# Causal attention on one core: the chunks for the row maxima are dealt out to the steps by a table

## The chip, the core and the metric

The kernel runs on one core of a Trainium2 chip. A core has TensorE (PE, matrix products), VectorE (DVE), ScalarE (ACT), GpSimd (POOL) and SyncE (SP), which issues most of the DMAs. Each runs its own list of instructions in order, and they meet only at semaphores. The metric is the time of one execution on the device in microseconds (us), as the median of several runs.

## What is computed

The reference is one block of a transformer: adaptive layer norm, causal attention with rotary position codes, a second attention over the batches' positions, a mixture of eight experts, and norms. The change touches the first attention alone. Cut to that:

```python
B, T, D, N_HEADS = 4, 1024, 256, 16             # head size 16
h = _layernorm(x) * (1 + ca) + sa
q = rope(heads(h @ W_q.T + b_q)); k = rope(heads(h @ W_k.T + b_k)); v = heads(h @ W_v.T + b_v)
scores = einsum('bhtd,bhsd->bhts', q, k)
probs = softmax((scores + causal_mask) / sqrt(16))
out = einsum('bhts,bhsd->bhtd', probs, v)       # then W_o, the gate and the residual
```

## The kernel before

**Rounds, groups, steps.** `one_round` is written out four times, once for each batch. A round goes through 4 groups of 4 heads (g = 0 to 3), each of 12 steps, and then 3 pieces that finish the batch. Such a pair (g, s) is a place. A step is one block of 128 keys against up to 512 queries: `STEP` lists steps 0 to 3 for the first half of the queries and 4 to 11 for the second. Masking leaves columns out, so a step has 512, 384, 256, 128, then five times 512, and 384, 256, 128 columns of queries for each head. For each step PE makes the scores of four heads in two halves (`scores_for_exp`, L692, with the mask added by L690 on diagonal blocks), ACT takes Exp of each half (L895), and PE multiplies the probabilities of the step before by the values (`weigh_values`, L708). There are two score buffers, one for each half, so PE waits for ACT's Exp of the step before.

**Row maxima.** Softmax needs the maximum of each row before the scores can be used. So the scores are computed twice. The first time is well ahead, in 48 chunks a group (`CHUNK`: 12 a head, 128 to 512 keys wide). PE writes a chunk into one of two banks of `bank_ps` (`score_chunk`, L666, or L605 in a form of four narrow products, for the chunk between the two halves of `weigh_values`), and DVE takes its row maximum (`chunk_maximum`: L992 where the diagonal needs a mask, L996 where it doesn't). PE may write a bank only after DVE has read the chunk of two turns before.

**What the steps of a group carry.** Besides the scores of group g, its steps carry chunks of group g + 1 and, from step 8 on (`EARLY_STEP`), the first 16 of group g + 2. Group 3 carries those of the next batch's group 0. In a step the chunks are spread: one before the scores, one after each half, one after each half of `weigh_values`, and what is left at the end of the step. `chunks_at` says how many stand at a place: 4 in most of them, 4 or 5 in group 3, none in the first step of group 0 and 4 or 5 after it.

**From the maxima to the next group.** After the chunks of step 7 DVE combines them (`group_maxima`, L1002). PE transposes the result in step 8 (L676). After the chunks of step 9 DVE splits it into three bf16 parts (`split_maxima`, L1011, L1012, L1015, L1016). SP moves these into three rows of the queries' operand with three DMAs (L429). PE waits for them ahead of the first scores of the next group.

**Work of the next batch.** In the first three batches group 0 and 1 also carry the next batch's projections (`project`, L640 and L647), which use the same two banks. They stand at steps 6 to 11 of group 0 and 0 to 7 of group 1. DVE normalises the next input in steps 4 and 5 of group 0 (`norm`, L955), after the step's chunks, and shuffles for the rotation in steps 1, 3, 5 and 7 of group 1 (L960). GpSimd rotates and splits q and k in group 1 and early group 2 (L512, L515, L520, L524, L529). ACT takes some of these splits too.

Where `divide_output` runs, DVE does L1021 and L1022, after the chunks of steps 2 and 7.

## Time and profile before

| | us |
|---|---|
| median of 3 runs | 1338.27 (1337.97 to 1342.16) |
| the profiled execution | 1332.88 |
| its span, first to last instruction | 1331.1 |
| PE busy | 1003.5 (75%) |
| DVE busy | 784.3 (59%) |
| ACT busy | 564.2 (42%) |
| GpSimd busy | 333.9 (25%) |

The first attention, with its four batches, runs from about 190 to 865 us of the span. What follows it, the second attention and the experts, is not touched by the change. PE's busy share includes time in which a product has been issued and is still in the array, so it overstates PE's load. The useful unit is a step: the window from a step's first Exp (L895) to the next step's first Exp.

### The profile page before, as it was taken

The page shows a single profiled execution, that of the slowest core. Times are in us where ns is not written, and L with a number is a line of the kernel's source. Part 1 is how long each engine was busy: PE and PEld are TensorE (multiplying, and loading weights), DVE is VectorE, ACT ScalarE, POOL GpSimd, SP SyncE. Part 2 cuts the span into 40 slices and gives each one's busy share as a digit, 9 for nine tenths or more (in the row PEclk, how much of TensorE's full clock was granted, in tenths as well). Part 3 has the DMA queues.
Part 4 walks back from the last instruction along what each step waited for, and adds up shares of the span by engine and source line. Part 5 has one row for each costly group of instructions (what it writes and reads, how often), then busy time and mean ns, then how long its engine had stood idle before and what let it go on. Part 6 is the DMA issues. An engine that isn't in the chain of part 4 may idle for free. (4 is left out here: it accounts for less than half of the span.)

```text
span 1331.1 us, 21593 instructions
## 1 busy us (share of the span) xinstructions
PE 1003.5 (75%) x8303; PEld 603.4 (45%) x8303; DVE 784.3 (59%) x2238; ACT 564.2 (42%) x1017; POOL 333.9 (25%) x194
## 2 busy tenths in 40 slices
PE   2596979979889889898798899928998988604600
PEld 0385844444444444444444444514666666503600
DVE  2281747676775777675767788024676654510287
ACT  0220025456444556354564455714665555301122
POOL 1351001660014630216600110021110000068174
PEclk8797979989999989999999999968999998656955
DMA  4939791027570059150175600053103000173534
GB/s 139 338 129 250 178 138 43 1 73 112 58 119 31 1 131 109 54 96 1 73 111 58 116 2 3 2 145 122 31 18 143 1 1 1 23 142 116 169 114 125
DMA packets 95367, 117.08 MB, mean 88 GB/s; under 512 B 11727, under 2 KB 73000, under 8 KB 95137
## 3 DMA queue, kind: packets, MB, share of 16 engines
q1 hardware_dynamic: 85760, 103.32, 35.5%
q0 software_dynamic: 3072, 6.07, 1.6%
q10 hardware_dynamic: 6432, 6.30, 1.5%
q8 instruction: 66, 1.08, 0.4%
q14 instruction: 37, 0.30, 0.1%
HBM read 81.92 MB, written 35.68 MB: 88 GB/s over the span
## 5 line engine op out<-in xcount | busy, mean ns | idle before, releaser
L895 ACT ACTIVATE pt<-st_ps 128x1024 f32<-128x1024 f32 (+3 forms) x384 | 295.9, 809 | 228.4 <-PE st_ps L692 219.7
L992 DVE CUSTOM_DVE_ANT_0 junk<-bank_ps,tri 128x128 bf16<-128x128 f32 (+3 forms) x512 | 245.2, 487 | 108.3 <-PE bank_ps L666 81.4
L666 PE MATMUL bank_ps<-ks,qs 96*128 96x512 bf16 (+3 forms) x619 | 202.4, 334 | 69.4 <-DVE mp L996 35.7
L996 DVE TENSOR_REDUCE mp<-bank_ps 128x1 f32<-128x512 f32 x256 | 176.6, 690 | 81.1 <-PE bank_ps L666 69.3
L692 PE MATMUL st_ps<-qs,ks 99*128 99x512 bf16 (+3 forms) x768 | 202.8, 331 | 0.9 <-ACT pt L895 0.7
L708 PE MATMUL o_ps<-pt,vp 128*17 128x256 f32 (+3 forms) x3072 | 186.6, 334 | 0.1
L666 PEld LDWEIGHTS bank_ps<-ks,qs 96*128 96x128 bf16 x619 | 65.5, 106 | 174.7 <-DVE mp L996 76.0
L690 PE MATMUL st_ps<-after,ident 128*128 128x128 bf16 x512 | 104.6, 225 | 11.5 <-ACT pt L895 10.6
L708 PEld LDWEIGHTS o_ps<-pt,vp 128*17 128x17 f32 x3072 | 69.3, 98 | 73.0 <-issue 35.3
L564 POOL TENSOR_TENSOR xn<-xn,sw 128x512 f32<-128x512 f32 x16 | 20.2, 1265 | 300.6 <-DVEq L1038 300.6
L692 PEld LDWEIGHTS st_ps<-qs,ks 99*128 99x128 bf16 x768 | 75.3, 100 | 41.2 <-ACT pt L895 2.6
L690 PEld LDWEIGHTS st_ps<-after,ident 128*128 128x128 bf16 x512 | 50.4, 100 | 34.4 <-ACT pt L895 18.5
L640 PE MATMUL bank_ps<-ht,wqk 128*128 128x512 f32 x128 | 61.0, 608 | 2.1 <-DVE mp L996 2.0
L1289 PE MATMUL b_a_ps<-b_h_t,b_w_in 128*128 128x512 f32 x128 | 60.1, 614 | 1.6 <-ACT b_q L1409 0.9
L1497 POOL TENSOR_TENSOR b_hb<-b_h,b_bias_out 128x1024 f32<-128x1024 f32 x8 | 18.8, 2354 | 168.5 <-DVE y_all L1580 131.7
L1791 POOL DMA_INDIRECT slots_in<-y_all,e_to_i x32 | 31.4, 980 | 97.2 <-DVEq L1870 87.8
L512 POOL TENSOR_TENSOR sw<-qk,sin 128x1024 f32<-128x1024 f32 x16 | 37.6, 2355 | 66.1 <-ACT qk L851 59.1
L605 PE MATMUL bank_ps<-ks,qs 96*32 96x512 bf16 (+2 forms) x596 | 54.2, 345 | 0.0
L1884 DVE TENSOR_TENSOR e_res<-e_p_ps,held_b_sb 128x512 f32<-128x512 f32 x16 | 11.1, 691 | 72.2 <-PE e_p_ps L1728 72.2
L1433 ACT ACTIVATE b_pr<-b_s_ps,b_negm 128x128 f32<-128x128 f32 x128 | 45.2, 368 | 16.2 <-DVE b_negm L1564 16.1
L851 ACT ACTIVATE qk<-bank_ps,bqk 128x512 f32<-128x512 f32 x32 | 22.0, 687 | 66.0 <-PE bank_ps L640 66.0
L1719 PE MATMUL e_t_ps<-held_ident,e_rows 128*128 128x128 f32 x64 | 9.9, 310 | 52.5 <-DMA e_rows<-slots_in 52.5
(219 smaller groups left out, 1760.4 us busy)
## 6 DMA issues: line engine op xcount, KB each, us to landing
qk_scratch<-part SPq DMA_DIRECT2D x16, 768.0 KB, 3.8
qs<-qk_scratch SPq DMA_DIRECT2D x96, 128.0 KB, 9.4
ks<-qk_scratch SPq DMA_DIRECT2D x96, 128.0 KB, 9.6
xn<-in_x SPq DMA_DIRECT2D x6, 1024.0 KB, 6.5
pt<-in_w_t SPq DMA_DIRECT2D x5, 1024.0 KB, 14.0
xb<-in_x SPq DMA_DIRECT2D x4, 1024.0 KB, 10.9
x<-xn SPq DMA_DIRECT2D x4, 1024.0 KB, 5.4
b_x<-x SPq DMA_DIRECT2D x32, 128.0 KB, 2.7
```

What stands on the lines that cost most here:

```text
L512: nc.gpsimd.tensor_tensor(sw[:, s % 2, :], qk[:, s, :], sin[:], ALU.mult).then_inc(t2_ready, 1)
L605: last = nc.tensor.matmul(out[part], lhs_t[:, part], rhs, start=start, stop=stop, skip_group_check=True)
L640: last = nc.tensor.matmul(bank, wqk[:, k, s * P:(s + 1) * P], ht[:, k, half * HALF:(half + 1) * HALF], start=(k == 0), stop=(k == KC - 1))
L666: last = nc.tensor.matmul(bank, queries, ks[g][0:SROWS, j, k0:k0 + keys], start=True, stop=True)
L690: nc.tensor.matmul(st_ps[:, h, i, off:off + P], ident16[:], after16[:], start=True, stop=False, skip_group_check=True)
L692: last = nc.tensor.matmul(st_ps[:, h, i, off:HALF], ks[g][0:SROWS + MROWS, j, kb * P:(kb + 1) * P], qs[g][0:SROWS + MROWS, j, qh * HALF + ...
L708: last = nc.tensor.matmul(o_ps[32 * j:32 * j + DH + 1, lo:hi], vp[:, kb, J * g + j, :], pt[:, s % PT_BUFS, j, lo:hi], start=(kb == 0 and p ...
L895: nc.scalar.activation(pt[:, s % PT_BUFS, 2 * h:2 * h + 2, off:HALF], st_ps[:, h, :, off:HALF], ACT.Exp, scale=DH ** -0.5).then_inc(exp_do ...
L992: ins = nc.vector.tensor_tensor_reduce(out=junk[:, turn % 2, 0:keys], in0=bank_ps[:, turn % 2, 0:keys], in1=tri[:, HALF - keys:HALF], scal ...
L996: ins = nc.vector.tensor_reduce(mp[:, row, 1:2], bank_ps[:, turn % 2, 0:keys], AX.X, ALU.max)
L1289: last = nc.tensor.matmul(a_ps[:, m, :], w_in[:, k, first:first + P], h_t[:, k, :], start=(k == 0), stop=(k == KC - 1))
L1433: nc.scalar.activation(pr[k % 3][:, a, :], s_ps[:, a // 2, (a % 2) * P:(a % 2 + 1) * P], ACT.Exp, bias=negm[k % 2][:, a:a + 1], accum_out= ...
```

## The change

A table `SHARE` gives the number of chunks at each step of each group. Groups 1 and 2 get 5, 4, 3, 2, 4, 5, 4, 5, 6, 5, 3, 2 in place of twelve times 4. Group 0 gets 5, 4, 3, 2, 3, 3, 6, 6, 6, 5, 3, 2 in place of 0, 4, 5, 4, 5, 4, 5, 5, 4, 4, 4, 4. Group 3 gets 5, 5, 3, 2, 6, 6, 6, 6, 5, 4, 4, 4 in place of 4, 5, 5, 5, 5, 4, 5, 5, 5, 5, 4, 4. The three last pieces keep 2, 3, 3. The chunks' order, their total and everything else stay. In the last batch only groups 0, 1 and steps 0 to 7 of group 2 have chunks, before and after.

```diff
+SHARE = {0: (5, 4, 3, 2, 3, 3, 6, 6, 6, 5, 3, 2), G - 1: (5, 5, 3, 2, 6, 6, 6, 6, 5, 4, 4, 4), G: (2, 3, 3)}
+for _g in range(1, G - 1):
+    SHARE[_g] = (5, 4, 3, 2, 4, 5, 4, 5, 6, 5, 3, 2)
+
+
 def chunks_at(place, last):
 
     g, s = place
     if g >= G - 1 and last:
         return []
+    first = sum(SHARE[g][:s])
     if g == G:
-        return [(G + 1, ch) for ch in range(*((8, 10), (10, 13), (13, 16))[s])]
-    if g == G - 1 and s >= 10:
-        return [(G + 1, ch) for ch in range(4 * s - 40, 4 * s - 36)]
-    if g == G - 1:
-        return [(G, ch) for ch in range(CHUNKS * s // 10, CHUNKS * (s + 1) // 10)]
-    if g == 0 and s < EARLY_STEP:
-        rest, steps = CHUNKS - EARLY, EARLY_STEP - 1
-        return [(1, ch) for ch in range(EARLY + rest * max(s - 1, 0) // steps, EARLY + rest * s // steps)]
-    if s < EARLY_STEP:
-        return [(g + 1, ch) for ch in range(EARLY + 4 * s, EARLY + 4 * s + 4)]
-    return [(g + 2, ch) for ch in range(4 * (s - EARLY_STEP), 4 * (s - EARLY_STEP) + 4)] if g + 2 < G else []
+        return [(G + 1, EARLY // 2 + first + n) for n in range(SHARE[g][s])]
+    here = CHUNKS if g == G - 1 else CHUNKS - EARLY
+    if first < here:
+        return [(g + 1, CHUNKS - here + first + n) for n in range(SHARE[g][s])]
+    return [(g + 2, first - here + n) for n in range(SHARE[g][s])] if g != G - 2 else []
```

How this moves instructions is shown at two places. The first is PE in step 3 of group 2. `st_ps<-qs2,ks2` are the scores of group 2, `bank_ps<-ks3,qs3` chunks of group 3, `o_ps` the values. From the second chunk of the step on, before:

```order
L666 MATMUL bank_ps<-ks3,qs3 128x128
L690 MATMUL st_ps<-after16,ident16 128x128
L692 MATMUL st_ps<-qs2,ks2 128x128
L690 MATMUL st_ps<-after16,ident16 128x128
L692 MATMUL st_ps<-qs2,ks2 128x128
L666 MATMUL bank_ps<-ks3,qs3 128x512
L708 MATMUL o_ps<-pt,vp 17x128 x4
L605 MATMUL bank_ps<-ks3,qs3 32x256 x4
L708 MATMUL o_ps<-pt,vp 17x128 x4
```

And of the change, from the same second chunk on:

```order
L666 MATMUL bank_ps<-ks3,qs3 128x128
L690 MATMUL st_ps<-after16,ident16 128x128
L692 MATMUL st_ps<-qs2,ks2 128x128
L690 MATMUL st_ps<-after16,ident16 128x128
L692 MATMUL st_ps<-qs2,ks2 128x128
L708 MATMUL o_ps<-pt,vp 17x128 x8
```

The third and the fourth chunk of the step are gone from it; they now stand in step 4.

The second place is DVE in step 9 of group 1, where the maxima of group 2 are split. The `junk` and `mp` rows are chunk maxima of group 3. Before, from the third chunk of the step on:

```order
L996 TENSOR_REDUCE mp<-bank_ps 128x1
L992 ISA junk,mp<-bank_ps,tri 128x256
L992 ISA mp 128x1
L1011 CAST mpart<-misc_ps 32x128
L1012 TENSOR_TENSOR mres<-misc_ps,mpart 32x128
L1015 CAST mpart<-mres 32x128
L1016 TENSOR_TENSOR mpart<-mres,mpart 32x128
```

And of the change, from the same chunk on:

```order
L996 TENSOR_REDUCE mp<-bank_ps 128x1
L992 ISA junk,mp<-bank_ps,tri 128x256
L992 ISA mp 128x1
L996 TENSOR_REDUCE mp<-bank_ps 128x1
L992 ISA junk,mp<-bank_ps,tri 128x384
L992 ISA mp 128x1
L996 TENSOR_REDUCE mp<-bank_ps 128x1
L1011 CAST mpart<-misc_ps 32x128
L1012 TENSOR_TENSOR mres<-misc_ps,mpart 32x128
L1015 CAST mpart<-mres 32x128
L1016 TENSOR_TENSOR mpart<-mres,mpart 32x128
```

Three chunks that stood behind the split now stand ahead of it. The same holds in group 0.

## Rows read from the trace of the kernel before

**Rows 1.** The page: busy time of the engines, and two costliest groups of instructions.
```profile
PE 1003.5 (75%) x8303; PEld 603.4 (45%) x8303; DVE 784.3 (59%) x2238; ACT 564.2 (42%) x1017; POOL 333.9 (25%) x194
...
L895 ACT ACTIVATE pt<-st_ps 128x1024 f32<-128x1024 f32 (+3 forms) x384 | 295.9, 809 | 228.4 <-PE st_ps L692 219.7
```

**Rows 2.** Busy time by window; last batch, steps without chunks: start:end, length, engines, PE clock.
```profile
core 0: us, PE busy (x) PEld busy (x) DVE busy (x) ACT busy (x) POOL busy (x), PEclk, DMA share, GB/s
837.15:853.69 16.54, 14.75 (x169) 6.59 (x168) 1.36 (x4) 13.72 (x18) 0.00 (x0) 1.00 0.00 1
843.25:844.58 1.33, 1.33 (x23) 0.66 (x20) 0.00 (x0) 0.66 (x2) 0.00 (x0) 1.00 0.00 0
829.67:837.15 7.48, 7.47 (x114) 3.96 (x113) 1.36 (x6) 5.19 (x8) 0.00 (x0) 1.00 0.02 6
```

**Rows 3.** Windows of group 1, last batch: steps 0-7; 3; 4; 8-11.
```profile
775.08:796.74 21.66, 19.89 (x223) 9.72 (x221) 17.71 (x56) 13.87 (x19) 0.00 (x0) 1.00 0.01 2
782.72:785.86 3.14, 2.26 (x31) 1.16 (x29) 2.72 (x8) 0.70 (x2) 0.00 (x0) 1.00 0.00 0
785.86:788.16 2.30, 2.08 (x29) 0.81 (x28) 2.18 (x8) 2.30 (x3) 0.00 (x0) 1.00 0.00 0
796.74:808.07 11.33, 10.43 (x144) 5.52 (x142) 10.05 (x35) 5.30 (x8) 0.00 (x0) 1.00 0.02 4
```

**Rows 4.** Windows of group 3, first batch: steps 0-7; 2-3; 4-7.
```profile
324.05:347.31 23.26, 21.58 (x229) 9.82 (x227) 20.01 (x66) 14.05 (x18) 0.00 (x0) 1.00 1.08 122
329.51:335.19 5.68, 4.93 (x62) 2.14 (x60) 5.19 (x19) 1.87 (x4) 0.00 (x0) 1.00 1.08 123
335.19:347.31 12.12, 11.63 (x119) 5.02 (x120) 10.29 (x35) 8.34 (x9) 0.00 (x0) 1.00 1.08 124
```

**Rows 5.** Timeline of DVE, last batch: end of the split, groups 0, 1, 2.
```profile
769.63 0.28 DVE L1016 TENSOR_TENSOR mpart<-mres,mpart 32x128 bf16<-32x128 f32 x1
...
802.62 0.28 DVE L1016 TENSOR_TENSOR mpart<-mres,mpart 32x128 bf16<-32x128 f32 x1
...
832.25 0.28 DVE L1016 TENSOR_TENSOR mpart<-mres,mpart 32x128 bf16<-32x128 f32 x1
```

**Rows 6.** The tile mpart: the DMAs of L429, from issue to landing.
```profile
DMA to landing us min/median/max: 1.8/1.9/3.2
```

**Rows 7.** Window of group 0, last batch: steps 0-5.
```profile
741.74:757.03 15.29, 13.90 (x157) 6.32 (x156) 12.02 (x40) 9.62 (x13) 0.00 (x0) 1.00 1.02 162
```

**Rows 8.** Windows, second batch: group 0 steps 0-3, 4-5, 6-11; group 1 steps 0-7, 8-11.
```profile
375.73:385.39 9.66, 8.69 (x101) 4.18 (x100) 7.35 (x25) 5.26 (x9) 0.00 (x0) 1.00 1.01 243
385.39:393.83 8.44, 6.49 (x64) 2.81 (x63) 7.30 (x24) 5.81 (x7) 0.00 (x0) 1.00 1.08 120
393.83:422.50 28.67, 27.26 (x233) 12.54 (x232) 16.29 (x52) 14.04 (x20) 5.27 (x3) 1.00 0.28 56
422.50:459.76 37.26, 33.94 (x268) 17.67 (x268) 24.52 (x66) 19.34 (x25) 27.67 (x12) 1.00 0.00 1
459.76:478.14 18.38, 13.07 (x144) 6.71 (x142) 14.69 (x37) 9.07 (x12) 14.76 (x7) 0.81 0.24 88
```

**Rows 9.** Groups of instructions by line and form: the normalisation on DVE.
```profile
L955 DVE TENSOR_SCALAR xn<-xb,stat 128x256 f32<-128x256 f32 x32 | 11.0, 408 | 0.1
```

**Rows 10.** Timeline of DVE, second batch, group 1: the split and what follows it.
```profile
466.55 1.70 DVE L1015 CAST mpart<-mres 32x128 bf16<-32x128 f32 x1
468.29 2.11 DVE L1016 TENSOR_TENSOR mpart<-mres,mpart 32x128 bf16<-32x128 f32 x1
470.33 0.67 DVE L996 TENSOR_REDUCE mp<-bank_ps 128x1 f32<-128x512 f32 x1
```

**Rows 11.** Timeline of GpSimd over the same stretch.
```profile
466.04 2.14 POOL L529 TENSOR_TENSOR part<-qk,part 128x1024 bf16<-128x1024 f32 x1
468.12 2.13 POOL L524 TENSOR_TENSOR qk<-qk,part 128x1024 f32<-128x1024 f32 x1
470.20 2.19 POOL L529 TENSOR_TENSOR part<-qk,part 128x1024 bf16<-128x1024 f32 x1
```

## The prediction

> **What bounds the kernel now.** I read the page first, then the windows of single steps, then the timelines around one place that looked wrong.
>
> The page [rows 1] names no engine that is always busy: PE 75%, DVE 59%, ACT 42%. It does show a ring: ACT's Exp (L895) idles 228 us, 220 of them for PE's score products, and PE's and DVE's own rows name each other. So I cut the attention of the first part into steps. A step's window runs from its first Exp to the next step's first Exp.
>
> Steps without chunks give the floor. In the last batch, steps 0 to 7 of group 3 take 16.54 us and steps 8 to 11 of group 2 take 7.48 us; step 3 alone takes 1.33 us [rows 2]. The same steps with four chunks each, in group 1 of that batch, take 21.66 and 11.33 us [rows 3]. The price of four chunks is very uneven: step 3 goes from 1.33 to 3.14 us, while step 4 stays at 2.30 us, where ACT is busy throughout (2.30 of 2.30). In step 3 ACT is busy 0.70 us and DVE 2.72 of 3.14: there DVE's maxima set the end.
>
> How fast can DVE take chunks? In the first batch, group 3 packs 38 chunks into steps 0 to 7 in 23.26 us [rows 4]. DVE is busy 20.01 of them; less two divisions of 0.67 us (an estimate from L1021 and L1022, which the kernel runs there), that is 0.58 us a chunk. This is DVE's pace with its two banks, short waits included. It also prices a chunk that is added where there is room: 38 chunks cost only 1.60 us more than the 32 of [rows 3], so 0.27 us each.
>
> So the change trades chunks that cost about 0.6 to 0.8 us (step 3) for chunks that cost 0.27 to 0.58 us.
>
> **Groups 1 and 2, steps 0 to 7, where no projection runs** (group 2 in four batches, group 1 in the last). There are 32 chunks before and after; they go from 4 each to 5, 4, 3, 2, 4, 5, 4, 5. Step 3 with two chunks needs 2 x 0.58 = 1.16 us of DVE, below its floor of 1.33, so I take 1.5 us in place of 3.14: -1.6. Step 2 loses one chunk: -0.3. Steps 0, 5 and 7 gain one each: 3 x 0.27 = +0.8. The sum is -1.1 us. The bounds: 3 x 0.58 = +1.7 and nothing for step 2 gives +0.1; additions at nothing and step 3 at its floor give -2.1.
> Group 2 has no chunks in its last four steps, so nothing follows that could take this back: 4 x -1.1 = **-4.4 us**.
>
> **Last batch, steps 8 to 11 of groups 0 and 1.** Here the split of the maxima (L1011 to L1016) comes after step 9's chunks, and its result must go through three DMAs (L429) before the next group's first scores. Step 8 and 9 now hold 11 chunks instead of 8, so DVE reaches the split 3 x 0.58 = 1.74 us later. From the split's end to the next group's first Exp there are 808.07 - 802.90 = 5.17 us before the change, filled with eight chunks; five remain. How far can this shrink? In group 2, where DVE has nothing to do then, it is still 837.15 - 832.53 = 4.62 us [rows 5]: the DMAs land 1.9 us after their issue [rows 6], and they are issued one after the other. So only 0.55 us come back, and steps 8 to 11 get 1.2 us longer. Group 1 of the last batch: -1.1 + 1.2 = **+0.1 us**.
> Group 0 of the last batch: steps 0 to 5 take 15.29 us [rows 7] with 22 chunks, none in step 0. Now there are 20, five of them in step 0: 20 x 0.58 = 11.6, and about 1.2 us of idle DVE in steps 3 to 5 (an estimate from the floor, since 2, 3 and 3 chunks fill 1.2 to 1.7 us of steps of 1.5 to 2.3): 12.8 us, -2.5. Ahead of the split stand 23 chunks in place of 18 from step 6 on. Before, 12.88 us passed from 757.03 to the split's end at 769.91 [rows 5]; five more are 2.9 us, of which 0.6 fit into present waits: +2.3. Then the 0.55 again: **-0.75 us**.
>
> **First three batches, group 0.** Steps 0 to 3 take 9.66 us [rows 8] with 13 chunks. Now 14, five of them in step 0, which had none; step 3 has two. I take -1.2 (bounds 0 and -2). Steps 4 and 5 take 8.44 us with DVE busy 7.30: nine chunks and the normalisation of the next batch (L955, eight of 0.41 us [rows 9]). With six chunks, 3 x 0.58 = -1.7. Steps 6 to 11 take 28.67 us with 26 chunks beside eight projections; 28 now, 2 x 0.27 to 2 x 0.58, +0.9. Sum -2.0, three times: **-6.1 us**.
>
> **First three batches, group 1, steps 0 to 7.** 37.26 us [rows 8] with a projection in each. PE is busy 33.94 of them and DVE 24.52, so PE sets most ends and a moved chunk changes little: -0.5 to -1 in step 3, +0.3 each in steps 0, 5 and 7. I take **0** (bounds -1 and +1 for each batch).
>
> **First three batches, the split of group 1.** This is the place that looked wrong. Steps 8 to 11 take 18.38 us, 7 us more than in the last batch [rows 3, 8], at a granted clock of 0.81. On DVE two tiny operations of the split take 1.70 and 2.11 us [rows 10]; in the last batch the second takes 0.28 [rows 5]. GpSimd runs one operation of 2.1 us after another meanwhile [rows 11], and both DVE operations end within 0.2 us of the end of one of these: the first at 468.25 (468.18), the second at 470.40 (470.25). The Trainium skill, page "SBUF — State Buffer", section "Who interferes with whom", says that DVE and GpSimd share a pair of SBUF ports, and that whichever instruction starts first holds it to its end. The trace agrees.
> The change puts three chunks (512, 384 and 512 columns) ahead of this split. At DVE's pace that is 1.8 us, so the first blocked operation starts at about 468.35, just behind the end of the GpSimd operation at 468.12 to 468.18. It then waits for the next one (470.25), and its follower for the one after (472.4). DVE is free at 472.5 and not at 470.33: +2.1. Behind it five chunks stand in place of eight, which now run at PE's low clock; I give 1.3 us back. **+0.8 us each, +2.4**. Were the stall a thing of the moment and not tied to GpSimd's row of operations, it would be gone 1.8 us later: DVE free at 468.9, -2.7 each and a sum of -19.6. By the rule of the Trainium skill on that page it can't be avoided while GpSimd has work, and the sum stays as below.
>
> **First three batches, group 3.** 48 chunks go from 4 or 5 each to 5, 5, 3, 2, 6, 6, 6, 6, 5, 4. Steps 2 and 3 take 5.68 us with ten chunks, steps 4 to 7 12.12 us with 19 [rows 4]. Five chunks in steps 2 and 3: 2.9 + 0.67 for a division = 3.6, -2.1. 24 chunks in steps 4 to 7: 24 x 0.58 = 13.9, +1.8; step 0 +0.2. **-0.3 us** for all three.
>
> **What is free.** The chunk at a step's fourth slot is issued as four narrow products (L605); there are 26 of them in a batch, not 40, since small steps don't reach that slot. PE's order loses rows, but they ran side by side. Queues: SP, ACT and GpSimd keep their order; only what they wait for moves. Behind DVE's longer step 8 stand PE's transposes of the maxima (L676), which need only group_maxima of step 7, ahead of these chunks.
>
> **Sum.** -4.4 + 0.1 - 0.75 - 6.1 + 0 + 2.4 - 0.3 = -9.1 us. The profiled execution took 1332.88 us (span 1331.1 and 1.8 around it), 5.4 us below the median of the three runs, 1338.27. The program around the first part is untouched, so I take the difference over: 1323.8 for such an execution, **1329.2 us** for the median.
>
> **Rivals.**
> *No change.* DVE's pace holds everywhere, and an added chunk costs 0.58 and not 0.27. For it: DVE is busy 27.8 of 33 us in group 1 of the last batch. Against it: [rows 4]. Price: 15 additions in groups 1 and 2 x 0.31 = 4.7, the late steps of group 0 +0.9, group 1 beside the projections at its bound, +3: together 8.6. Time 1337.8.
> *Slower.* The delayed split decides. Three chunks ahead of it cost 1.8 us in each of the three groups, both blocked operations wait for a whole GpSimd operation, and nothing comes back behind them, as PE starts again at the low clock: +2.5 each and not +0.8, so +5.1 against my sum. It needs the first rival's price of chunks too to end above the time before; then 1337.8 + 5.1 = 1342.9. It turns to slower once the stalls' 7.5 us exceed what steps 2 and 3 give. A GpSimd operation that waits for ACT in a longer step would shorten it.
> *Larger gain.* The first blocked operation starts 0.25 us earlier than I think, before 468.12, and waits for the same GpSimd operation as now. DVE is then free at 470.3 as before, with three chunks fewer behind it: -1.3 each in place of +0.8, -6.3. Time 1322.9. By the port rule of the Trainium skill ("SBUF — State Buffer", section "Who interferes with whom") who started first decides, so this would be all or nothing at each of the three places.
> That the change does not do what it says is excluded by the order of the instructions: the counts in each step are as written.
>
> **How the numbers follow.** Forecast 0.50 (1324 to 1335), larger gain 0.17, no change 0.20, slower 0.13. The forecast's own bounds, from the sums above, are about -15 and +1. A measurement of this kernel can tell about 0.3%, 4 us, from no change; faster means below 1334.3. Of the forecast 0.47 lies there, and nearly all of the larger gain, 0.17, and 0.02 of no change: 0.66. Within: 0.22. Slower: 0.12. The range of 1319 to 1341 leaves out some 0.06 on either side.
>
> **What would show it.** Step 3 of group 2 at 1.4 to 1.6 us in every batch, and group 2's steps 0 to 7 at 20.5. Steps 4 and 5 of group 0 at 6.7 in the first three batches. L1015 and L1016 together at 3.5 to 4 us in group 1 there, 1.8 to 2.2 us later against the GpSimd operations than now. In the last batch 4.6 us from the split's end to the next group. It would be wrong if group 3's four steps of six chunks took over 14.5 us, or if the split's stall went away or came up in another group.

## The result, and the profile after

| | before | changed |
|---|---|---|
| median, first comparison | 1339.12 us (13 runs) | 1345.54 us (13 runs, 1341.02 to 1352.24) |
| ratio of the two, 95% interval | | 1.0052, 1.0032 to 1.0071 |
| the same kernels on another chip | 1337.32 (18 runs) | 1344.48 (7 runs), ratio 1.0050, 1.0029 to 1.0071 |
| span of the profiled execution | 1331.1 | 1347.0 |

The change makes the kernel slower by 0.5%. The forecast of 1329.2 had the wrong sign, and its range ended at 1341. The page of the changed kernel, which answers to [rows 1]:

```profile
span 1347.0 us, 21269 instructions
...
PE 1014.4 (75%) x8141; PEld 605.8 (45%) x8141; DVE 780.2 (58%) x2238; ACT 564.8 (42%) x1017; POOL 334.0 (25%) x194
...
L895 ACT ACTIVATE pt<-st_ps 128x1024 f32<-128x1024 f32 (+3 forms) x384 | 296.3, 809 | 231.8 <-PE st_ps L692 222.3
```

ACT does the same work and waits 3.4 us more for the scores. PE's busy time grows by 11 us though it has fewer instructions; its mean granted clock went from 0.895 to 0.891. The first attention can be cut out by its first and last Exp. Before, then changed (columns as in [rows 2]):

```profile
190.03:862.57 672.54, 595.15 (x6004) 301.38 (x6005) 459.48 (x1384) 364.20 (x489) 176.95 (x84) 0.98 0.36 61
```
```profile
189.88:872.79 682.91, 601.99 (x5837) 300.38 (x5838) 452.19 (x1376) 364.69 (x489) 177.21 (x84) 0.97 0.35 60
```

It takes 10.4 us more. The program behind it takes 5.7 us more, with the same instructions. That second part says little of the change: a kernel with the very instructions of before (`e0_same`, below) has 475.1 us there, where before has 468.5 and the changed kernel 474.2.

Now the stretches of the last batch. First group 2, steps 0 to 7 and step 3; then group 1, steps 0 to 7 and 8 to 11, and of these steps 8 and 10 alone; then group 0, steps 0 to 5 and 6 to 11:

```profile
819.07:839.89 20.82, 19.80 (x215) 9.38 (x213) 16.91 (x53) 13.98 (x18) 0.00 (x0) 1.00 0.01 2
827.06:828.66 1.60, 1.60 (x25) 0.87 (x23) 1.23 (x4) 0.65 (x2) 0.00 (x0) 1.00 0.04 10
...
784.78:805.87 21.09, 20.05 (x215) 9.32 (x213) 17.19 (x55) 13.98 (x18) 0.00 (x0) 1.00 0.01 2
805.87:819.07 13.20, 11.04 (x138) 5.56 (x137) 10.34 (x36) 5.41 (x9) 0.00 (x0) 1.00 0.02 4
805.87:810.58 4.71, 3.79 (x37) 1.72 (x36) 3.86 (x14) 1.94 (x3) 0.00 (x0) 1.00 0.00 0
813.47:816.85 3.38, 2.23 (x29) 1.28 (x30) 2.50 (x11) 1.20 (x3) 0.00 (x0) 1.00 0.03 5
...
750.49:764.09 13.60, 12.81 (x142) 5.95 (x140) 10.68 (x34) 9.56 (x13) 0.00 (x0) 1.00 1.05 174
764.09:784.78 20.69, 17.75 (x202) 8.61 (x200) 16.67 (x54) 9.29 (x12) 5.26 (x2) 1.00 0.37 74
```

Before, for the first two and the last of these, where [rows 3] and [rows 7] have no counterpart:

```profile
808.07:829.67 21.60, 19.83 (x221) 9.55 (x219) 17.65 (x56) 13.87 (x18) 0.00 (x0) 1.00 0.01 2
815.71:818.86 3.15, 2.27 (x31) 1.17 (x29) 2.73 (x8) 0.71 (x3) 0.00 (x0) 1.00 0.00 0
...
757.03:775.08 18.05, 16.85 (x206) 8.38 (x205) 15.76 (x53) 9.18 (x13) 5.26 (x2) 1.00 0.37 78
```

Step 3 does what was forecast: 1.60 us for 3.15. Steps 0 to 7 as a whole give 0.8 us in group 2 and 0.6 in group 1 [rows 3]. But steps 8 to 11 of group 1 take 13.20 us for 11.33 [rows 3], and steps 6 to 11 of group 0 take 20.69 for 18.05, more than the 1.7 that steps 0 to 5 give [rows 7].

The second batch, group 0 in steps 6 to 11, and group 1 in steps 0 to 7 and 8 to 11, answers to [rows 8]:

```profile
395.71:426.81 31.10, 28.35 (x229) 12.89 (x230) 17.13 (x54) 14.09 (x20) 5.26 (x3) 1.00 0.20 47
426.81:464.47 37.66, 34.10 (x261) 17.28 (x261) 24.04 (x65) 19.41 (x25) 27.73 (x12) 1.00 0.00 1
464.47:484.28 19.81, 14.56 (x138) 6.85 (x137) 13.43 (x37) 9.18 (x12) 13.98 (x7) 0.74 0.21 75
```

These stretches are 2.4, 0.4 and 1.4 us longer. To compare all 192 steps, I took each step's length from Exp to Exp in both traces. Summed over the four batches, against before:

| group | forecast | first trace | second trace (`e17_after_again`) |
|---|---|---|---|
| 0 | -6.9 | +3.5 | +1.3 |
| 1 | +2.5 | +7.3 | +8.1 |
| 2 | -4.4 | -1.4 | -2.4 |
| 3 | -0.3 | +1.0 | +1.3 |
| sum | -9.1 | +10.4 | +8.3 |

The two traces agree to 0.05 us in most steps. They differ in ten, by up to 2 us. Step 8 of group 1 is +2.7, +2.8 and +1.4 us in the first three batches of the one and +2.7, +1.4 and +1.4 of the other, and step 10 of the second batch differs by as much the other way (-0.9 and +0.5). In the last batch, step 11 of group 1 is -0.4 in the one and +0.8 in the other.

**What happens in step 8.** PE in group 1 of the second batch. The one wait on PE's timeline between 464.4 and 467, with the reason in brackets, and four windows that make up this step:

```profile
466.75 0.50 PE L666 MATMUL bank_ps<-ks,qs 96*128 96x384 bf16 x1 [1.56 <-DVE mp L992]
```
```profile
464.47:466.40 1.93, 0.72 (x5) 0.26 (x3) 1.74 (x4) 1.93 (x3) 0.00 (x0) 1.00 0.00 0
466.40:468.40 2.00, 1.65 (x13) 0.60 (x17) 1.21 (x7) 0.95 (x2) 1.74 (x1) 0.51 0.00 0
468.40:470.40 2.00, 1.79 (x15) 0.41 (x7) 1.04 (x3) 0.00 (x0) 2.00 (x2) 0.64 0.03 8
470.40:471.74 1.34, 0.94 (x8) 0.67 (x9) 1.06 (x4) 0.00 (x1) 1.34 (x2) 1.00 0.00 0
```

The same place before:

```profile
461.71 0.34 PE L666 MATMUL bank_ps<-ks,qs 96*128 96x384 bf16 x1 [1.39 <-DVE mp L992]
```

DVE ends step 7 there: a division, the shuffle (L960, 1.30 us) and the maxima (L1002), and PE waits for a bank. The wait was 1.39 us before, and the clock stayed at 1.00 (2.4 GHz). With a fifth chunk in step 7 it is 1.56, and the granted clock fell to 0.51 (about the lower level, 1.2 GHz), just when six chunks stood ahead. The same 384-column product took 0.50 us in place of 0.34. The step takes 7.27 us; in the third batch, after a wait of 1.57 us without a fall, it takes 5.87, and before 4.48. So the fall costs 1.4 us in this step.

Over the group it costs less. Behind step 8 comes the split, whose operations wait for GpSimd [rows 10, 11]. The windows of steps 8 and 10 of the second batch, and PE's wait in step 10, in the first trace, with the fall, and then in the second trace of the same kernel (`e17_after_again`), without it:

```profile
464.47:471.74 7.27, 5.09 (x37) 1.94 (x36) 5.05 (x16) 2.88 (x4) 5.08 (x3) 0.77 0.01 2
474.63:480.93 6.30, 3.33 (x28) 1.64 (x29) 4.51 (x12) 2.14 (x4) 4.86 (x3) 0.66 0.10 32
478.17 0.39 PE L666 MATMUL bank_ps<-ks,qs 96*128 96x256 bf16 x1 [2.92 <-DVE mp L992]
```
```profile
460.66:466.53 5.87, 3.79 (x37) 1.71 (x36) 5.05 (x16) 2.88 (x3) 3.67 (x2) 1.00 0.01 3
469.43:477.13 7.70, 3.33 (x28) 1.64 (x29) 5.91 (x11) 2.13 (x3) 6.26 (x3) 0.66 0.08 26
474.37 0.39 PE L666 MATMUL bank_ps<-ks,qs 96*128 96x256 bf16 x1 [4.33 <-DVE mp L992]
```

Step 10 gives the 1.4 us back, as PE waits 1.4 us less there, and steps 8 to 11 differ by 0.4 us in all (19.81 and 19.40). So in the changed kernel the fall is a small part of the loss. The pile of chunks in step 8, 1.39 us without a fall, is the larger one.

Over all twenty traces of this study the fall goes with the longer wait. In thirteen of them step 7 of group 1 has four chunks, and PE waits 1.39 to 1.42 us in step 8 of the first three batches: one fall of the clock in 39. In seven it has five, and PE waits 1.56 to 1.60 us: eleven falls in 21, each of which lengthens step 8 by 1.3 to 1.8 us. No kernel here moves the fifth chunk of step 7 alone, so that this chunk and its wait bring the fall is argued from these counts and not shown.

### The profile page after: what moved, and what is told of

It is laid out like the page before. It is cut to its first block and busy times, and to the rows that moved or that the text cites. A ratio compares the mean times of both kernels' runs of the same rounds, so it can differ in the third digit from the quotient of the medians.

```text
span 1347.0 us, 21269 instructions
## 1 busy us (share of the span) xinstructions
PE 1014.4 (75%) x8141; PEld 605.8 (45%) x8141; DVE 780.2 (58%) x2238; ACT 564.8 (42%) x1017; POOL 334.0 (25%) x194
## 3 DMA queue, kind: packets, MB, share of 16 engines
q8 instruction: 65, 1.06, 0.4%
## 5 line engine op out<-in xcount | busy, mean ns | idle before, releaser
L666 PE MATMUL bank_ps<-ks,qs 96*128 96x512 bf16 (+3 forms) x673 | 219.3, 336 | 73.8 <-DVE mp L992 30.0
L708 PE MATMUL o_ps<-pt,vp 128*17 128x256 f32 (+3 forms) x3072 | 181.2, 339 | 0.1
L666 PEld LDWEIGHTS bank_ps<-ks,qs 96*128 96x128 bf16 x673 | 70.4, 105 | 201.0 <-DVE mp L992 64.5
L1804 POOL DMA_INDIRECT e_got<-slots_out,e_from_i x32 | 34.4, 1076 | 39.5 <-DVEq L1891 28.9
```

Of the source, the lines that this page charges most:

```text
L666: last = nc.tensor.matmul(bank, queries, ks[g][0:SROWS, j, k0:k0 + keys], start=True, stop=True)
L708: last = nc.tensor.matmul(o_ps[32 * j:32 * j + DH + 1, lo:hi], vp[:, kb, J * g + j, :], pt[:, s % PT_BUFS, j, lo:hi], start=(kb == 0 and p ...
L1804: nc.gpsimd.indirect_dma_start(out=got[:, t, :], out_offset=None, in_=slots_out, in_offset=bass.IndirectOffsetOnAxis(ap=frm_i[:, t:t + 1], ...
```

## The experiments

All counts below are of steps 0 to 11. `old` means the counts of before, written as a table; where nothing else is said, a kernel has these everywhere. The columns "attention" are from the first to the last Exp in the profiled execution.

| kernel | median us | ratio to before | attention us |
|---|---|---|---|
| before | 1338.27 | | 672.5 |
| changed, two traces | 1345.54, 1344.48 | 1.0052, 1.0050 | 682.9, 680.8 |
| e0_same | 1338.69 | 0.9996 (0.9972 to 1.0021) | 671.8 |
| e1_early12 | 1341.42 | 1.0034 (1.0013 to 1.0055) | 674.1 |
| e2_late12 | 1348.87 | 1.0067 (1.0043 to 1.0091) | 684.4 |
| e3_group0 | 1341.13 | 1.0022 (1.0002 to 1.0042) | 678.3 |
| e4_group3 | 1339.36 | 1.0004 (0.9983 to 1.0024) | 672.9 |
| e5_split_ahead | 1345.40 | 1.0054 (1.0031 to 1.0076) | 679.2 |
| e6_slot | 1345.72 | 1.0054 (1.0031 to 1.0078) | 679.8 |
| e7_psum_split | 1328.03 | 0.9928 (0.9902 to 0.9954) | 662.8 |
| e11_psum_again | 1326.44 | 0.9909 (0.9883 to 0.9935) | 664.7 |
| e10_early2_psum | 1329.03 | 0.9936 (0.9913 to 0.9959) | 662.9 |
| e12_odd_psum | 1332.50 | 0.9934 (0.9910 to 0.9957) | 666.6 |
| e13_five_psum | 1334.11 | 0.9955 (0.9935 to 0.9975) | 665.6 |
| e14_undo_late_psum | 1334.98 | 0.9971 (0.9944 to 0.9999) | 671.8 |
| e8_after_psum | 1341.71 | 1.0014 (0.9993 to 1.0035) | 676.3 |
| e9_late_psum | 1342.86 | 1.0020 (0.9998 to 1.0042) | 672.7 |
| e15_undo_late, e16 again | 1345.92, 1346.11 | 1.0054, 1.0056 | 678.6, 676.8 |

**The parts alone.** Four kernels each take one part of the new table.

```diff
 e1: groups 1, 2
-    SHARE[_g] = (4, 4, 4, 4, 4, 4, 4, 4, 4, 4, 4, 4)
+    SHARE[_g] = (5, 4, 3, 2, 4, 5, 4, 5, 4, 4, 4, 4)
 e2: groups 1, 2
+    SHARE[_g] = (4, 4, 4, 4, 4, 4, 4, 4, 6, 5, 3, 2)
 e3: group 0
+    0: (5, 4, 3, 2, 3, 3, 6, 6, 6, 5, 3, 2)
 e4: group 3
+    G - 1: (5, 5, 3, 2, 6, 6, 6, 6, 5, 4, 4, 4)
```

> Only steps 0 to 7 of groups 1 and 2 get the new counts (5, 4, 3, 2, 4, 5, 4, 5); steps 8 to 11 keep four each, groups 0 and 3 are as before. Theory 'last slot': a chunk is dear only where it is the sixth of its step, because it stands at the step's end, directly ahead of the next step's first chunk. There is no sixth chunk here, so the gain of step 3 stays: group 2's steps 0 to 7 get 0.75 us shorter in each batch, those of group 1 in the last batch 0.6, and the whole is 3 to 5 us faster than before. Rival 'DVE's pace': any count that is added costs DVE's 0.58 us and comes back later, so group 1 in the last batch is as long as before (33.0 us) within 0.3, and the whole within 2 us of before. Rival 'three more chunks ahead of the split': the same as the first theory here, as the split keeps its place.

> Only steps 8 to 11 of group 1 get the new counts (6, 5, 3, 2); all else is as before. 'Last slot' and 'the delayed split' both expect these four steps to get longer: 1.5 to 2 us in the last batch, 1.5 to 2.5 us in the first three, so the whole 6 to 9 us slower than before. They differ in where: 'last slot' wants it in step 8 itself (4.5 us and more in the last batch, 3.3 before), 'the delayed split' wants step 8 at most 1.2 us longer and the rest in steps 10 and 11. 'DVE's pace' expects no change beyond 0.5 us in the last batch, since four steps hold 16 chunks before and after.

> Only group 0 gets its new counts. 'Last slot': steps 0 to 5 get 1.4 to 1.7 us shorter, steps 6 to 8, each of six chunks, get 0.5 to 1.2 us longer each, and the group ends 0.5 to 1 us longer in the last batch; the whole 0 to 4 us slower than before. 'DVE's pace' and 'the delayed split' expect steps 6 and 7 at most 0.3 us longer each, with the loss in steps 9 to 11.

> Only group 3 of the first three batches gets its new counts, with six chunks in steps 4 to 7. No split of the maxima follows within it. 'Last slot': the group gets 0.3 to 0.5 us longer, since the four steps of six take back what step 3 gives; the whole +1 us, not to be told from no change. 'The delayed split' expects a gain of 1 to 2 us in each group, since nothing waits for the chunks there: 3 to 6 us faster.

In group 2 steps 8 to 11 carry no chunks, so what is said here of the late steps of groups 1 and 2 is group 1 alone.

By the steps, `e1_early12` takes 0.77 us off steps 0 to 7 of group 2 in each batch and 0.25 off group 1 of the last batch, and nothing off the projected ones. Yet its median is 0.34% above before, which neither of its two theories had. `e2_late12` loses 0.67%, by its median more than the whole change, though the intervals overlap: +2.1, +1.5, +1.8 and +3.0 us in group 1's four batches. Group 0 alone is a small loss (its interval begins at 1.0002), group 3 alone is nothing: what its step 3 gives (1.56), steps 5 and 7 take (0.9 and 1.1). So the largest part of the loss lies, taken alone, in the late steps of group 1. The four parts sum to 1.27%, more than twice the 0.52% of the whole, so they don't add up. For e1's median, see the wait in step 8 above: its three waits were of 1.57 to 1.60 us, and none of them brought a fall in this one trace. At eleven in 21 they would on average bring 3 x 0.52 x 1.4 = 2.2 us (an estimate from the counts above and step 8's own cost), if the stall behind gave nothing back. The medians differ by 2.8 us, the ratio gives 4.5. In the two traces of `e15_undo_late`, which has the same late steps and the same split (`e16_undo_late_again` is the second), three falls made steps 8 to 11 longer than without one by about 2.7, 2.4 and 0.2 us; step 11 alone moves such sums by up to 1 us.

**The control.**

> Control: the new form of the function with the old counts, so the same instructions as before on every engine. All theories expect no change, 0.9980 to 1.0020. It shows how much of a profile moves by itself: step 5 of group 0 in the second batch, 5.31 us before, was 6.67 us with the change and 7 to 8.2 us in three of the four kernels since, whether or not they touch group 0. If that is chance and not the change, it appears here too, at 6 us and more, and so does a part after the first attention of 468 to 474 us.

The time is that of before. Its trace shows how much two executions of the same instructions differ: nothing in most steps, up to 1.3 us in steps 10 and 11, and 6.6 us behind the attention. Step 5 of group 0 in the second batch stays at 5.31 us here. But it is 7.66 us in `e1_early12` and 8.21 in `e2_late12`, at a granted clock of 0.78 and 0.59, though both have the old counts in group 0, and 5.31 again in `e6_slot`. So it changes by chance, though this control did not catch it, and `e2_late12`'s attention holds 2.9 us of it. Of the 6.6 us behind the attention, 2.1 come at one place, 150 us after it, and the others at later ones. The window from 1012 to 1018 us, of before and then of e0_same, whose attentions end within 0.3 us of each other:

```profile
1012.00:1018.00 6.00, 4.27 (x31) 3.65 (x31) 3.13 (x8) 0.37 (x2) 0.00 (x0) 0.89 0.40 115
```
```profile
1012.00:1018.00 6.00, 3.88 (x17) 3.91 (x18) 3.52 (x9) 0.70 (x3) 0.00 (x0) 0.65 0.33 89
```

PE issues 17 products in one and 31 in the other, at a granted clock of 0.65 and 0.89. Spans of single profiled executions can't be compared to better than some 6 us for that reason; I compare steps.

**Is it the delayed split?** `e5_split_ahead` has the counts of e2 and moves the split back ahead of step 9's chunks. `e6_slot` has the counts of e2 and moves the sixth chunk from the step's end to just after the second half of the scores.

```diff
 e5
+                    if g < G - 1 and s == EARLY_STEP + 1:
+                        split_maxima(r, g + 1)
                     for chunk in chunks_at(place, r.last):
...
-                            if s == EARLY_STEP + 1:
-                                split_maxima(r, g + 1)
 e6
                             next_chunk()
+                            if h and SHARE[g][s] == 6:
+                                next_chunk()
```

> The counts of the last-half experiment (group 1's steps 8 to 11 with 6, 5, 3, 2, all else as before), and the split of the maxima is moved ahead of the chunks of step 9, in groups 0 to 2. So six chunks stand ahead of it from step 8 on, not eleven (eight in the kernel before). 'The delayed split' expects steps 9 to 11 of group 1 in the last batch to lose what they had gained, 1.5 us, and steps 8 to 11 in the first three batches 1 us each. 'Last slot' expects step 8 to stay 1.0 us too long, and no more than 0.5 us gained elsewhere.

> The counts of the last-half experiment, and in a step of six the sixth chunk's turn comes right after the second half of the scores (two chunks in a row there), so none is left for the step's end, ahead of the next step's first chunk. Order and number of the chunks on DVE stay. 'Last slot' expects step 8 of group 1 to fall back from +1.06 to under +0.5 us in every batch, and the whole 2 us or more below the last-half experiment. 'DVE's pace' and 'the delayed split' expect PE to meet the same waits for a bank a little sooner in the step: step 8 within 0.3 us of +1.06, steps 9 to 11 unchanged within 0.3.

With the split ahead, group 1 gets 1.4, 1.9, 0.8 and 1.8 us back against e2. The ratio falls from 1.0067 to 1.0054 only, within the intervals, since group 0 of the last batch then loses 2.7 us (3.3 of it in step 9): there the cast takes 1.21 us, to the end of a GpSimd operation of 4.53 us, and PE's clock falls after a wait of 1.68 us. Step 8 keeps its +1.06. The chunk's slot is worth 0.35 us of that and no more (in one batch of `e6_slot` the clock falls in step 8). So by the steps there are two costs: the late split, and the pile in step 8.

**Is it the stall beside GpSimd?** The changed kernel's split in group 1 of the second batch, on DVE:

```profile
474.54 0.27 DVE L1011 CAST mpart<-misc_ps 32x128 bf16<-32x128 f32 x1
474.84 0.28 DVE L1012 TENSOR_TENSOR mres<-misc_ps,mpart 32x128 f32<-32x128 f32 x1
475.16 0.21 DVE L1015 CAST mpart<-mres 32x128 bf16<-32x128 f32 x1
475.40 2.10 DVE L1016 TENSOR_TENSOR mpart<-mres,mpart 32x128 bf16<-32x128 f32 x1
```

Only L1016 is stalled here, while before both were [rows 10]. In the three batches the two take 2.4, 2.3 and 3.7 us together, where before has 3.7 to 3.8 in each. The stall got shorter by 1.3 us in the two batches where the clock had fallen in step 8: the cast came later by the fall and ran almost free, in 0.33 and 0.21 us. In `e17_after_again` it is 2.4 us in the one batch with the fall and 3.7 in the two without. `e7_psum_split` has the old counts and keeps the first remainder in PSUM, so that no operation of the split reads two operands from SBUF, and the cast reads none:

```diff
+                rest = misc_ps[0:J * NT, P:2 * P]
                 hand_over(nc.vector.tensor_copy(mpart[:, 0, :], misc_ps[0:J * NT, 0:P]))
-                nc.vector.tensor_tensor(mres[:], misc_ps[0:J * NT, 0:P], mpart[:, 0, :], ALU.subtract)\
...
-                hand_over(nc.vector.tensor_copy(mpart[:, 1, :], mres[:]))
-                nc.vector.tensor_tensor(mpart[:, 2, :], mres[:], mpart[:, 1, :], ALU.subtract).then_inc(m_split, 1)
+                hand_over(nc.vector.tensor_tensor(rest, misc_ps[0:J * NT, 0:P], mpart[:, 0, :], ALU.subtract))
+                hand_over(nc.vector.tensor_copy(mpart[:, 1, :], rest))
+                hand_over(nc.vector.tensor_tensor(mpart[:, 2, :], rest, mpart[:, 1, :], ALU.subtract))
```

> The old counts; in the split of the maxima the first remainder is kept in PSUM (free columns of misc_ps) and not in SBUF, so that its cast and the last subtraction read at most one operand from SBUF. The numbers computed are the same. If the long cast and subtraction of group 1 wait for a pair of SBUF ports that GpSimd holds, both take their 0.2 to 0.3 us everywhere, step 10 of group 1 falls from 7.1 to 3 to 4 us in the first three batches, and the whole gets 9 to 12 us faster. If they wait for something else (the semaphore, the bank, the clock), they stay at 1.7 and 2.1 us and the time does not change.

> The same kernel as e7_psum_split (old counts, the split's first remainder kept in PSUM), beside the other three on one chip: 1328 us, 0.993 of the kernel before, by its first run (1328.03, ratio 0.9902 to 0.9954). If that was one chip's chance the ratio is above 0.996.

Once 0.9928, once 0.9909: the stall is gone and with it, by these ratios, 10 to 12 us. Durations of the split's operations over all 16 groups, min/median/max ns, before and then `e7_psum_split`:

```profile
L1015 DVE CAST mpart<-mres x16: 214/214/1701, 167.3 to 832.0; 32x128 bf16<-32x128 f32 x16
L1016 DVE TENSOR_TENSOR mpart<-mres,mpart x16: 278/280/2111, 167.6 to 832.2; 32x128 bf16<-32x128 f32 x16
```
```profile
L1014 DVE CAST mpart<-misc_ps x16: 277/278/279, 168.3 to 823.8; 32x128 bf16<-32x128 f32 x16
L1015 DVE TENSOR_TENSOR mpart<-misc_ps,mpart x16: 278/278/278, 168.6 to 824.1; 32x128 bf16<-32x128 f32 x16
```

Now the same split under the new counts, all of them (`e8_after_psum`) or the late ones of groups 1 and 2 alone (`e9_late_psum`). And the early ones of group 2 alone, where each batch gains 0.8 us by its steps (`e10_early2_psum`).

```diff
 e9: groups 1, 2
+    SHARE[_g] = (4, 4, 4, 4, 4, 4, 4, 4, 6, 5, 3, 2)
 e10: group 2
+    SHARE[2] = (5, 4, 3, 2, 4, 5, 4, 5, 4, 4, 4, 4)
```

> The changed kernel's counts everywhere, with the split of the row maxima rewritten so that its cast and its subtractions read no more than one operand from SBUF (the first remainder stays in PSUM); the split no longer waits beside GpSimd's operations. Against the old counts with the same split (e11_psum_again, about 1328). Theory A, the change loses mainly because three more chunks stand ahead of a split that GpSimd then holds up, and TensorE's clock falls in the wait that follows: without the hold-up the split of 1 us fits, most of the loss goes, and the time is within 3 us of e11_psum_again (1326 to 1331), group 1's steps 8 to 11 within 0.6 us of the old counts' in each batch. Theory B, the loss is in the steps of five and six chunks themselves (step 8 +1.06 us in the last batch, groups 0 and 1): it stays whole, the time is 5 to 8 us above e11_psum_again (1333 to 1336), and step 8 of group 1 is 0.7 us or more over the old counts' in every batch.

> The old counts, but 6, 5, 3, 2 chunks in steps 8 to 11 of groups 1 and 2, with the split that keeps its first remainder in PSUM. The same counts with the old split took 1348.9 us, 1.0067 of the kernel before. Theory A (delayed split held up by GpSimd): 1327 to 1330, within 2 us of e11_psum_again; in group 1's last batch the four steps sum to no more than 0.5 us over those of e11_psum_again. Theory B (the steps of six chunks): step 8 stays 1 us over and nothing gives it back; 4 x 1.1 in group 1 (2 gives nothing back either), 1332 to 1335.

> The old counts, but 5, 4, 3, 2, 4, 5, 4, 5 chunks in steps 0 to 7 of group 2 alone (the group that has nothing projected in its place), with the split that keeps its first remainder in PSUM. By the step times of e1_early12, where group 2's steps 0 to 7 sum to 0.77 us less in each of the four batches: 3.1 us below e11_psum_again, about 1325. The rival, by the time of e1_early12 (1.0034 of the kernel before although its steps say -1 to +1.6 us): what step 3 gives is taken back outside the steps, and the time is that of e11_psum_again or up to 2 us above it.

Theory A falls. Without any stall the changed counts cost 15 us (1341.71 against 1326.44), more than with it, and the late counts alone 16. Theory B falls short too: the medians are 5.7 and 7.9 us above its ranges. And the trace of `e9_late_psum` has only 8.0 of its 16 us in the attention. The other half is not explained; in that trace the untouched part behind the attention took 478.1 us, the longest of all. In `e8_after_psum` the attention is 11.5 us longer, and group 1 carries all of that: +4.7, +1.5, +6.1 and +1.3 us against `e11_psum_again`. The windows of steps 8, 9, 10 and 11 in group 1 of the second batch, of `e11_psum_again` and then of `e9_late_psum`:

```profile
455.50:460.00 4.50, 3.09 (x35) 1.43 (x33) 3.87 (x13) 2.88 (x3) 2.61 (x2) 1.00 0.00 0
460.00:462.87 2.87, 2.87 (x35) 1.45 (x32) 2.49 (x10) 2.48 (x3) 2.87 (x2) 1.00 0.00 0
462.87:465.79 2.92, 1.84 (x28) 0.90 (x28) 2.66 (x8) 2.02 (x5) 2.92 (x2) 1.00 0.07 14
465.79:468.81 3.02, 2.80 (x50) 1.73 (x51) 2.49 (x9) 1.71 (x3) 3.02 (x3) 1.00 0.70 257
```
```profile
459.04:464.60 5.56, 3.64 (x37) 1.57 (x35) 4.76 (x16) 2.88 (x3) 3.68 (x2) 1.00 0.00 0
464.60:467.49 2.89, 2.80 (x32) 1.16 (x29) 2.48 (x8) 2.46 (x3) 2.89 (x3) 1.00 0.00 0
467.49:472.42 4.93, 3.33 (x28) 1.64 (x29) 2.85 (x11) 2.14 (x3) 4.93 (x3) 0.71 0.17 60
472.42:475.00 2.58, 2.58 (x45) 1.60 (x44) 1.40 (x6) 1.72 (x4) 1.73 (x2) 0.90 1.03 376
```

Two chunks more in step 8: +1.06 us, at full clock, with DVE busy 0.9 us longer. One more in step 9: nothing. One less in step 10: +2.0, because PE first waits for DVE, which has the three moved chunks and the split ahead, and then runs at 0.71. The wait, and the windows before and after its end:

```profile
469.66 0.39 PE L666 MATMUL bank_ps<-ks,qs 96*128 96x256 bf16 x1 [1.55 <-DVE mp L992]
```
```profile
467.49:469.50 2.01, 0.57 (x5) 0.33 (x5) 1.62 (x5) 1.95 (x3) 2.01 (x1) 1.00 0.00 0
469.50:471.00 1.50, 1.34 (x17) 0.60 (x17) 0.75 (x6) 0.19 (x1) 1.50 (x2) 0.51 0.06 11
```

In the last batch the same step is only 0.5 us longer, after the same wait of 1.55 but at a clock of 1.00 throughout. With the old counts the wait is 1.00 us in all four batches, and the clock stays. Two chunks less in step 11 give 0.45 at best.

Here a fall in step 8 is not given back, as there is no stall behind it to shrink: in `e8_after_psum` group 1 takes 3.2 and 4.6 us more in the two batches with the fall than in the second one without.

`e10_early2_psum` is the candidate that the steps speak for. Its steps 0 to 7 are shorter by 0.77 in all four batches; its median is 2.6 us above `e11_psum_again`, with overlapping intervals. So that gain is not confirmed in the time, and `e7_psum_split` is the version that beats both kernels.

**A smaller dose, the other way, and one part undone.** `e12_odd_psum` and `e13_five_psum` change group 1's late steps only. `e14_undo_late_psum` and `e15_undo_late` are the whole change but for these steps in groups 1 and 2, with the new and with the old split.

```diff
 e12: group 1
+    SHARE[1] = (4, 4, 4, 4, 4, 4, 4, 4, 3, 5, 3, 5)
 e13: group 1
+    SHARE[1] = (4, 4, 4, 4, 4, 4, 4, 4, 5, 4, 4, 3)
 e14, e15: groups 1, 2
-    SHARE[_g] = (5, 4, 3, 2, 4, 5, 4, 5, 6, 5, 3, 2)
+    SHARE[_g] = (5, 4, 3, 2, 4, 5, 4, 5, 4, 4, 4, 4)
```

> The old counts with the split that keeps its first remainder in PSUM, but 3, 5, 3, 5 chunks in steps 8 to 11 of group 1 alone. In e11_psum_again's trace TensorE waits 1.41 us in step 8 and 1.07 us in step 10 of that group, and in steps 9 and 11 it is busy all the time; VectorE is busy 3.9 of 4.5 us in step 8. Theory B (a step's period is set by the pile of chunks on VectorE where it also shuffles or splits, so late chunks should leave steps 8 and 10): steps 8 and 10 lose 0.4 us each, 9 and 11 gain 0.3 each, -0.2 to 0 us a batch, 1325.5 to 1327.5. Its rival, that any departure from four chunks costs more than it gives: +0.5 us a batch or more, above 1328.5.

> As e12_odd_psum, but with 5, 4, 4, 3 chunks in those four steps, a smaller dose of what e9_late_psum did with 6, 5, 3, 2 (+16 us). If the pile in step 8 costs by the chunk, step 8 is +0.5 us in each batch and the whole is 2 to 3 us over e11_psum_again, 1328.5 to 1330. If the cost comes with the fall of TensorE's granted clock after the longer wait in step 10 (0.65 to 0.90 in steps 10 and 11 in e9_late_psum, 1.00 in e11_psum_again), one more wait below that of 1.6 us leaves the clock at 1.00, and the excess stays under 2.5 us; with the clock falling anyway it is 6 us or more.

> The changed kernel's counts but for one part undone: steps 8 to 11 of groups 1 and 2 have four chunks each again. With the split that keeps its first remainder in PSUM. e8_after_psum took 1341.7, e11_psum_again 1326.4. If the whole loss sits in those four steps of group 1: 1326 to 1329. If group 0's counts and the early steps hold a share of it: above 1331.

> The changed kernel itself with the same one part undone (steps 8 to 11 of groups 1 and 2 with four chunks), the split as in both kernels. If that part is the whole of the loss: 1337 to 1340, ratio to the kernel before 0.998 to 1.001. If the parts add up as measured apart (e1_early12 +0.34%, e3_group0 +0.22%, e4_group3 +0.04%), ratio 1.004 to 1.007, as slow as the whole change.

Steps 8 to 11 of the second batch's group 1 in `e13_five_psum`; the clock stays at 1.00:

```profile
455.23:459.88 4.65, 3.19 (x34) 1.17 (x32) 4.14 (x14) 2.88 (x4) 2.78 (x2) 1.00 0.00 0
459.88:462.70 2.82, 2.82 (x33) 1.44 (x34) 2.20 (x8) 2.67 (x3) 2.82 (x2) 1.00 0.00 0
462.70:466.16 3.46, 2.29 (x34) 1.23 (x33) 2.94 (x11) 2.04 (x3) 3.46 (x3) 1.00 0.06 11
466.16:469.25 3.09, 2.52 (x46) 1.54 (x45) 2.02 (x8) 1.67 (x3) 3.09 (x2) 1.00 0.83 304
```

The small dose costs 0.4, 0.7, 0.4 and 1.3 us in the four batches. Step 8 is only +0.15, and step 10 pays +0.5 although its own chunks are the same: one chunk more stands ahead of the split. The other way (3, 5, 3, 5) costs 0.4 to 0.8 as well: step 8 gives 0.2 and not the expected 0.4, step 10 pays 0.5 in the first three batches with one chunk less, which I can't explain. Both directions lose by their steps, as the rival had it. In the time, `e12_odd_psum` is not told apart from `e11_psum_again`, as the intervals overlap. `e13_five_psum` lies 7.7 us above it by the medians, with intervals that only touch, although the clock stayed and its attention is 0.9 us longer in the trace; that is above every forecast for a clock that stays, and open.

`e14_undo_late_psum` takes 1334.98. The late steps are thus 6.7 of the 15.3 us by the medians, which come from two chips (5.8 of 14 by the ratios); the rest of the table holds the other 8.5, where 1326 to 1329 left it almost nothing. In its trace step 8 of group 1 is 1.8 to 1.9 us longer in each of the first three batches, with four chunks in both kernels. What differs just ahead of it is the fifth chunk of step 7. Its wait and its window in the second batch, where `e11_psum_again` has 4.50 us at 1.00:

```profile
461.08 0.34 PE L666 MATMUL bank_ps<-ks,qs 96*128 96x384 bf16 x1 [1.57 <-DVE mp L992]
```
```profile
458.80:465.17 6.37, 4.80 (x35) 1.96 (x34) 4.33 (x14) 2.88 (x4) 4.18 (x2) 0.73 0.01 3
```

So in this trace the early half of the table costs 5.2 us in the late steps of group 1 of the first three batches, with the clock fallen in each. In other executions it may have fallen less often.

With the old split, undoing the late steps changes nothing in the median (1345.92), so both kernels ran again side by side.

> The kernel of e15_undo_late once more, beside the changed kernel on one chip, since its profiled execution (1336.9 us) lay below all nine of its timed ones (1338.7 to 1349.9). If the four late steps of group 1 carry 3 to 5 us of the loss, as its trace says, the ratio is 1.001 to 1.003 and lies 2 to 4 us under e17_after_again. If undoing them gives nothing, as its median says, both are at 1.005. In its trace group 1's last batch is -0.2 us against before, and group 0's batches are at +0.3 and +1.0, as in its first trace, or what differs between two executions of one kernel is larger than these.

> The changed kernel once more: 1.003 to 1.007 of the kernel before by its first timing. In its trace the last batch, which has nothing projected beside it, repeats to 0.1 us a step (group 0 +0.95, group 1 +1.29, group 2 -0.77 against before); group 1's step 8 of the first three batches repeats (+2.7, +2.8, +1.4) if its fall of the granted clock belongs to the kernel, and changes places if it is chance.

1346.11 and 1344.48: again no gain. In both traces, though, the attention is 4 us shorter with the late steps undone (678.6 and 676.8 against 682.9 and 680.8), and the last batch's group 1 is at -0.2 where the change has +1.3 and +2.5. Steps and medians disagree here by 4 to 5 us, in repeated measurements of both. How often the clock falls in an execution can make such a difference (one and two falls in step 8 in the traces of one kernel, two and one in those of the other), but only one execution in each run was traced. (The traced one of `e15_undo_late` is the fastest of its nine.) What the late steps cost with the old split stays open between 0 and 4 us once the early half is in place; alone they cost 0.67% (`e2_late12`).

## Why the prediction was wrong

**The failed step** is the price of moved chunks: the term "-6.1 us" for group 0 in the first three batches, which the paragraph on group 0 takes apart. It missed by 8.6 us in one trace and 6.5 in the other, the largest miss of the sum, and the added chunks that it priced at 0.27 to 0.58 cost 0.54 to 0.78 in steps of six. The late steps of group 1 missed by 3.7 us more.

**Step 3, and group 2: the mechanism right, the size too large.** Forecast -1.1 a batch for steps 0 to 7; measured -0.77 in every one, in both traces. Step 3 gave 1.5 us (1.6 forecast). Step 2 gave 0.1 and not 0.3. The added chunks cost 0.2 to 0.3 in steps 0 and 7 as forecast and nothing in step 5, but steps 1, 4 and 6, whose counts stay, take 0.4 more together. Step 11 then adds up to 1 us of waits that change from trace to trace.

**Group 0, first three batches.** The term "-6.1 us" came out at +2.5 in the first trace (+0.4 in the second; the difference is one stretch of steps 4 and 5 at a granted clock of 0.81 and 1.00). The second trace, third batch, by steps: 0 +0.91, 1 -0.16, 2 -0.76, 3 -0.53, 4 -0.84, 5 -0.59, 6 +0.78, 7 +0.54, 8 +1.15, 9 +0.41, 10 -0.43, 11 -0.17. Ten chunks came (+3.8 us) and ten went (-3.5). That is 0.38 us for one that comes and 0.35 for one that goes, and the sum is +0.3. By stretches: steps 0 to 3 gave 0.5 us for the forecast 1.2, steps 4 and 5 gave 1.4 for 1.7, and steps 6 to 11 cost 2.3 for 0.9. For the last I had charged 0.27 to 0.58 for "two more", by their net number. But five were added in steps 6 to 9 (+2.9) and three taken in steps 10 and 11 (-0.6). The price of 0.27 was read from group 3, where 38 chunks stand evenly; in steps of six one costs 0.54 to 0.78. Here the rival "no change", with 0.58 for an added chunk, was nearer. That 0.58 is not DVE's work, as the prediction has it: DVE's busy time less the divisions is (20.01 - 1.34) / 38 = 0.49 us a chunk. 0.58 is the length of the stretch less the divisions, (23.26 - 1.34) / 38, with all its waits.

**Group 3: nearly right.** Steps 2 and 3 together take 3.61 us, as 3.6 was worked out, and steps 4 to 7 take 14.38 (13.9 forecast, 14.5 the limit; in one batch of the second trace 14.67). The three batches sum to +1.0 for -0.3, and `e4_group3` shows no difference in time.

**Group 1, steps 0 to 7 beside the projections: right by itself.** Forecast 0; measured 0.0 to +0.4. But it left out what its last step hands on: in `e1_early12` PE's wait in step 8 grows from 1.39 to between 1.57 and 1.60 us, and the step takes 0.3 to 0.4 us more with four chunks, at full clock. The fall of the clock, where it comes, is on top. No term of the forecast had either.

**Group 1, steps 8 to 11: mis-sized, and for another reason.** The term was +0.8 in the first three batches and +1.2 in the last; measured +2.1, +1.4, +1.9 and +1.9 (+2.2, +1.0, +1.9 and +3.0 in the second trace). In the last batch the delay of the split and its give-back were as forecast: from its end (814.53) to the next group's first Exp (819.07) there are 4.54 us, and 4.6 was the floor. (In the second trace PE waits another 1.0 us there for the DMAs of the parts.) What was missing is step 8: +1.39 us, of which `e2_late12` shows 1.06 for its own two chunks and `e1_early12` 0.33 from the early half of the table. I had charged the chunks ahead of the split at DVE's pace in sum and had not looked where the pile falls. In the first three batches the forecast stall of 4 us came out at 2.4, 2.3 and 3.7: in two of three the first operation ran free, so the sentence that the stall can't be avoided while GpSimd has work was wrong. That helped by 1.3 us, but only in the batches where the fall of the clock in step 8 had cost as much. Without the fall the stall is as before, and the loss is the pile in step 8 (+1.4) and 0.5 us in step 10.

**The rival "slower"** forecast 1342.9 us by a stall whose cost is never given back. Its time is the nearest, but its cause is not the one: `e8_after_psum` and `e9_late_psum` have no stall and lose more. The part of it that holds is that PE starts again at the low clock (steps 10 and 11 of these groups run at 0.57 to 0.84).

**"The program around the first part is untouched, so I take the difference over"** holds only on average: single executions differ there by 6.6 us.

## What to carry to other kernels

In this ring of PE, DVE and ACT, moving equal work from crowded steps to others gained only in a step where DVE's chunks alone set the end (step 3, 1.5 us for two). Elsewhere, what came cost about what went gave. Price an added piece in the step that receives it, with the others already there, and not by an average of a stretch. Before work is moved ahead of a serial piece (here a shuffle, and the split), look at PE's wait behind it and at the granted clock of the window that follows: where it was 1.6 us and not 1.4, the clock fell in 11 of 21 cases and not in 1 of 39. Then look on to the end of the stretch: a stall behind it can give the loss back, as here. And the place that looked wrong in the profile was worth more than the change: a few lines that keep a 32x128 remainder in PSUM made the kernel 0.7 to 0.9% faster.
